# The FP4 feed-forward net, from a loop of one sequence a turn to an unrolled pipeline of three sequences

## The edit

Only the FP4 phase is changed. The loop is unrolled, and each engine gets an order of its own; a step in it carries a lag of 0, 1 or 2, so that in one turn an engine works on three sequences. Every tile's signal is a semaphore of its own. Three pieces of work move or change:

- the normalisation of the input goes from VectorE (four operations of 128 columns) to GpSimd (two of 512 columns);
- ScalarE makes the rounding constant in two operations instead of one, and VectorE's two fused operations become plain additions and subtractions;
- the subtraction for the hidden values goes from VectorE to GpSimd (`rounded`).

The core of the diff:

```diff
-B_AHEAD = ("stats", "normalise", "quotient", "x_exponent", "x_round", "turn_in", "first_gate")
-B_ORDER = [("stats",), ("gate", 2), ("normalise",), ("quotient",), ("gate", 3), ("x_exponent",), ("exponent", 0),
-           ("exponent", 1), ("x_round",), ("exponent", 2), ("exponent", 3), ("round", 0), ("round", 1),
-           ("turn_in",), ("turn_h", 0), ("round", 2), ("round", 3), ("first_gate", 0), ("turn_h", 1),
-           ("first_gate", 1), ("down", 0), ("turn_h", 2), ("down", 1), ("turn_h", 3), ("down", 2), ("down", 3),
-           ("add",)]
-
-
-def b_turns(eng, steps):
-    take(B_ORDER, B_AHEAD, steps, None, (0,))
-    with eng.Fori(0, B - 1) as i:
-        take(B_ORDER, B_AHEAD, steps, (i,), (i + 1,))
-    take(B_ORDER, B_AHEAD, steps, (B - 1,), None)
+B_TENSOR_ORDER = [(1, "gate", 0), (2, "turn_h", 3), (2, "turn_h", 2), (2, "turn_h", 1), (2, "turn_h", 0),
+                  (2, "down"), (0, "turn_in"), (0, "gate", 2), (0, "gate", 3), (0, "gate", 1)]
+B_VECTOR_ORDER = [(0, "stats"), (2, "summed", 3), (2, "exponent", 0), (2, "summed", 2), (1, "silu", 2),
+                  (1, "silu", 3), (1, "hidden", 2), (1, "hidden", 3), (1, "maxima", 2), (1, "silu", 1),
+                  (0, "x_maxima"), (1, "hidden", 1), (0, "x_reciprocal"), (1, "maxima", 3), (1, "maxima", 1),
+                  (1, "silu", 0), (2, "summed", 0), (0, "x_exponent"), (1, "hidden", 0), (1, "reciprocal", 1),
+                  (1, "reciprocal", 2), (1, "reciprocal", 3), (0, "x_rounded"), (1, "exponent", 1),
+                  (1, "maxima", 0), (1, "exponent", 3), (1, "exponent", 2), (1, "reciprocal", 0), (1, "summed", 1),
+                  (2, "add")]
+B_SCALAR_ORDER = [(2, "step", 0), (1, "gate", 1), (1, "gate", 0), (0, "x_step"), (2, "turn_h", 3),
+                  (2, "turn_h", 1), (2, "turn_h", 2), (2, "turn_h", 0), (1, "step", 1), (0, "turn_in"),
+                  (1, "step", 3), (1, "step", 2), (0, "gate", 2), (0, "gate", 3)]
+B_POOL_ORDER = [(0, "deviation"), (0, "normalise"), (2, "rounded", 3), (2, "rounded", 2), (2, "scaled", 2),
+                (0, "x_scales"), (0, "x_quotient"), (2, "scaled", 3), (2, "rounded", 0), (1, "scales", 2),
+                (2, "scaled", 0), (1, "quotient", 1), (1, "quotient", 2), (1, "quotient", 3), (1, "scales", 3),
+                (0, "x_scaled"), (1, "quotient", 0), (1, "rounded", 1), (1, "scales", 1), (1, "scales", 0),
+                (1, "scaled", 1)]
+B_BANK = {("gate", 0): 2, ("turn_h", 3): 3, ("turn_h", 2): 4, ("turn_h", 1): 0, ("turn_h", 0): 7, ("down",): 6,
+        ("turn_in",): 1, ("gate", 2): 4, ("gate", 3): 2, ("gate", 1): 6}
 
 
...
-    ln = Stats(sb, sem, "b", g)
-    V = sb("b_v", [P, L])
-    XS = sb("b_xs", [P, 3, L // BLK])
-    XW = sb("b_xw", [P, 6, L])
+    BN, AG, RR = sb("b_bn", [P, TL, 6]), sb("b_ag", [P, TL, 2]), sb("b_rr", [P, 2, TL])
+    BIG = sb("b_big", [P, 1])
+    V = sb("b_v", [P, TL, D])
+    XS = sb("b_xs", [P, 4, L // BLK])
+    XW = sb("b_xw", [P, 7, L])
...
-                v.wait_ge(ln.ready.sem, ln.ready.at(i))
-                v.wait_ge(x_n.sem, x_n.prior(i))
                 for t in range(TL):
-                    v.tensor_scalar(V[:, t * P:(t + 1) * P], tile2(X, i * TL + t), ln.mean(t), ln.scale(t),
-                                    ALU.subtract, ALU.mult).then_inc(v_ready.sem, 1)
-                v.wait_ge(v_ready.sem, v_ready.at(i, TL - 1))
-                v.wait_ge(x_scale.sem, x_scale.prior(i))
-                v.tensor_reduce(XS[:, 0, :], blocks(V[:]), AX.X, ALU.max, apply_absolute_value=True)\
-                    .then_inc(x_max.sem, 1)
+                    v.bn_stats(BN[:, t, :], X[:, i * TL + t, :]).then_inc(bn.sem, 1)
+                v.wait_ge(bn.sem, bn.at(i))
+                for t in range(TL):
+                    v.bn_aggr(AG[:, t, :], BN[:, t, :]).then_inc(ag_ready.sem, 1)
+
+            def x_maxima(i):
+                v.wait_ge(v_ready.sem, v_ready.at(i))
+                v.tensor_reduce(XS[:, 0, :], blocks(V[:].rearrange("p t d -> p (t d)")), AX.X, ALU.max,
+                                apply_absolute_value=True).then_inc(x_max.sem, 1)
+
+            def x_reciprocal(i):
                 v.wait_ge(x_max.sem, x_max.at(i))
-                v.tensor_scalar(XS[:, 1, :], XS[:, 0, :], SIXTH_UP, TINY, ALU.mult, ALU.max).then_inc(x_rec.sem, 1)
-                v.wait_ge(x_rec.sem, x_rec.at(i, 0))
-                v.reciprocal(XS[:, 1, :], XS[:, 1, :]).then_inc(x_rec.sem, 1)
+                v.tensor_scalar(XS[:, 3, :], XS[:, 0, :], SIXTH_UP, TINY, ALU.mult, ALU.max).then_inc(x_floor.sem, 1)
+                v.wait_ge(x_floor.sem, x_floor.at(i))
+                v.reciprocal(XS[:, 1, :], XS[:, 3, :]).then_inc(x_rec.sem, 1)
 
             def x_exponent(i):
                 v.wait_ge(x_n.sem, x_n.at(i))
...
  
             def x_rounded(i):
-                v.wait_ge(x_r.sem, x_r.at(i))
-                v.scalar_tensor_tensor(XW[:, 3, :], XW[:, 2, :], MAGIC, XW[:, 0, :], ALU.add,
-                                       ALU.add).then_inc(x_round.sem, 1)
-                v.wait_ge(x_round.sem, x_round.at(i, 0))
-                v.wait_ge(x_q.sem, x_q.prior(i))
-                v.scalar_tensor_tensor(XW[:, 4, :], XW[:, 2, :], MAGIC, XW[:, 3, :], ALU.add, ALU.subtract,
-                                       reverse1=True).then_inc(x_round.sem, 1)
-
+                v.wait_ge(x_big.sem, x_big.at(i))
+                v.tensor_tensor(XW[:, 4, :], XW[:, 3, :], XW[:, 0, :], ALU.add).then_inc(x_sum.sem, 1)
+                v.wait_ge(x_sum.sem, x_sum.at(i))
+                v.tensor_tensor(XW[:, 5, :], XW[:, 4, :], XW[:, 3, :], ALU.subtract).then_inc(x_round.sem, 1)
+
+            def silu(i, t):
+                v.wait_ge(g_th[t].sem, g_th[t].at(i))
+                v.scalar_tensor_tensor(GU[:, t, :], TH[:, t, :], 1.0, banks[:, B_BANK["gate", t], 0:FF0], ALU.add,
+                                       ALU.mult).then_inc(g_silu[t].sem, 1)
+
+            def hidden(i, t):
+                v.wait_ge(g_silu[t].sem, g_silu[t].at(i))
+                v.scalar_tensor_tensor(HH[:, t, :], GU[:, t, :], 0.5, banks[:, B_BANK["gate", t] + 1, 0:FF0], ALU.mult,
+                                       ALU.mult).then_inc(h_ready[t].sem, 1)
+
...
-            def rounded(i, t):
-                v.wait_ge(h_r.sem, h_r.at(i, t))
-                v.scalar_tensor_tensor(HW[:, t, 3, :], HW[:, t, 2, :], MAGIC, HW[:, t, 0, :], ALU.add,
-                                       ALU.add).then_inc(h_round.sem, 1)
-                v.wait_ge(h_round.sem, h_round.at(i, 2 * t))
-                v.scalar_tensor_tensor(HW[:, t, 3, :], HW[:, t, 2, :], MAGIC, HW[:, t, 3, :], ALU.add,
-                                       ALU.subtract, reverse1=True).then_inc(h_round.sem, 1)
...
+            def summed(i, t):
...
+                v.tensor_tensor(HW[:, t, 4, :], HW[:, t, 3, :], HW[:, t, 0, :], ALU.add).then_inc(h_sum[t].sem, 1)
...
+            p.memset(BIG[:], MAGIC).then_inc(filled, 1)
+
+            def deviation(i):
+                p.wait_ge(ag_ready.sem, ag_ready.at(i))
+                p.tensor_scalar(RR[:, 0, :], AG[:, :, 1], EPS, None, ALU.add).then_inc(rr_eps.sem, 1)
+                p.wait_ge(rr_eps.sem, rr_eps.at(i))
+                p.tensor_tensor(RR[:, 1, :], RR[:, 0, :], mhalf[:, 0:TL], ALU.pow).then_inc(rr_ready.sem, 1)
+
+            def normalise(i):
+                p.wait_ge(rr_ready.sem, rr_ready.at(i))
+                p.tensor_tensor(V[:], sequence(i), bc(AG[:, :, 0], D), ALU.subtract).then_inc(centred.sem, 1)
+                p.wait_ge(centred.sem, centred.at(i))
+                p.wait_ge(rr_ready.sem, rr_ready.at(i))
+                p.tensor_tensor(V[:], V[:], bc(RR[:, 1, :], D), ALU.mult).then_inc(v_ready.sem, 1)
+
...
+            def rounded(i, t):
+                p.wait_ge(h_sum[t].sem, h_sum[t].at(i))
+                p.tensor_tensor(HW[:, t, 4, :], HW[:, t, 4, :], HW[:, t, 3, :], ALU.subtract).then_inc(h_round[t].sem, 1)
 
...
+            def step(i, t):
+                a.wait_ge(h_e[t].sem, h_e[t].at(i))
+                a.activation(HW[:, t, 2, :], HW[:, t, 1, :], ACT.Relu, bias=g["magic"][:, 0:1], scale=MAGIC)\
+                    .then_inc(h_r[t].sem, 1)
+                a.wait_ge(h_r[t].sem, h_r[t].at(i))
+                a.activation(HW[:, t, 3, :], HW[:, t, 2, :], ACT.Identity, bias=BIG[:, 0:1]).then_inc(h_big[t].sem, 1)
...
             def gate(i, t):
-                pe.wait_ge(xt_ready.sem, xt_ready.at(i))
-                if t >= 2:
-                    pe.wait_ge(h_ready.sem, h_ready.at(i, t - 2))
-                else:
-                    pe.wait_ge(h_ready.sem, h_ready.prior(i, t + 2))
+                if t == 0:
+                    pe.wait_ge(h_ready[3].sem, h_ready[3].at(i))
+                elif t == 1:
+                    if i >= 2:
+                        pe.wait_ge(x_out.sem, x_out.at(i - 2))
+                elif t == 2:
+                    pe.wait_ge(xt_ready.sem, xt_ready.at(i))
                 for half in range(2):
```

(166 more changed lines are left out.)

41 lines of the change are left out of this document (14 added, 27 removed).

## What the kernel has to compute

```python
def fp4_quant_dequant(x):
    shape = x.shape
    xb = x.reshape(shape[:-1] + (shape[-1] // BLOCK, BLOCK))   # BLOCK = 16
    scale = jnp.max(jnp.abs(xb), axis=-1, keepdims=True) / 6.0
    scale = jnp.maximum(scale, jnp.float32(1e-12))
    xn = xb / scale
    idx = jnp.searchsorted(_MID, jnp.abs(xn))
    q = _GRID[idx] * jnp.sign(xn) * scale
    return q.reshape(shape)

def fp4_linear(x, w):
    xq = fp4_quant_dequant(x)
    wq = fp4_quant_dequant(w)
    return jnp.einsum('bsk,nk->bsn', xq, wq)

gate = fp4_linear(x, w_gate)      # 128 -> 352
y = fp4_linear(x, w_up)           # 128 -> 352
h = jax.nn.silu(gate) * y
return fp4_linear(h, w_down)      # 352 -> 128
```

## Where the time went without the edit

| | us |
|---|---|
| median of three runs | 1717.43 (1715.86 to 1717.93) |
| profiled execution, its own time | 1714.61 |
| its span | 1712.9 |
| PE busy | 1338.3 (78%) |
| DVE (VectorE) busy | 1180.6 (69%) |
| POOL (GpSimd) busy | 1057.1 (62%) |
| ACT (ScalarE) busy | 884.3 (52%) |

### One profiled run, no edit

The page is one execution under the profiler, slowest core; times in us unless marked ns, Lnnn a source line. Parts: engine busy times, 40 slices in busy tenths (PEclk is TensorE's granted clock), DMA queues, the critical chain, the costliest instruction groups (busy, mean ns, idle before and its releaser), DMA issues. The chain is left out here.

```text
span 1712.9 us, 38179 instructions
## 1 busy us (share of the span) xinstructions
PE 1338.3 (78%) x15421; PEld 923.1 (54%) x15421; DVE 1180.6 (69%) x2766; ACT 884.3 (52%) x1543; POOL 1057.1 (62%) x1070
## 2 busy tenths in 40 slices
PE   2788788344552378888889569999999999999986
PEld 1566556223432245555555236666666666666664
DVE  2888888598885266776777256777777777777753
ACT  2666565123231045665656345666666666666652
POOL 3888876154445244564564377777777777777760
PEclk8799899667776689999999889999999999999999
DMA  3000000000000111111110200000000000000000
GB/s 105 1 1 1 1 1 1 0 0 0 0 0 2 38 36 37 38 38 38 38 37 16 81 2 5 5 6 5 5 6 5 6 5 5 11 11 11 12 11 23
DMA packets 34775, 27.66 MB, mean 16 GB/s; under 512 B 15025, under 2 KB 32626, under 8 KB 34610
## 3 DMA queue, kind: packets, MB, share of 16 engines
q1 hardware_dynamic: 34610, 25.34, 4.8%
HBM read 8.02 MB, written 2.10 MB: 6 GB/s over the span
## 5 line engine op out<-in xcount | busy, mean ns | idle before, releaser
L2087 POOL TENSOR_TENSOR d_ss<-d_ss,mhalf 128x16 f32<-128x16 f32 x64 | 187.6, 2931 | 5.3
L1347 ACT ACTIVATE c_pt<-banks 128x512 f32<-128x512 f32 x256 | 141.7, 603 | 66.8 <-PE banks L1640 66.5
L1542 PE MATMUL banks<-c_ks,c_qs 128*128 128x384 bf16 (+3 forms) x512 | 123.1, 315 | 61.6 <-DMA c_qs<-c_part 57.6
L2092 POOL TENSOR_TENSOR d_qa<-d_qa,d_qb 128x1024 f32<-128x1024 f32 x64 | 150.5, 2362 | 0.0
L1479 POOL TENSOR_SCALAR_AFFINE_SELECT c_pt<-c_pt 128x384 f32<-128x384 f32 x128 | 66.7, 521 | 131.4 <-ACT c_pt L1347 131.4
L2279 PE MATMUL banks<-d_wq,d_ht 128*128 128x512 f32 x256 | 128.8, 628 | 16.5 <-DVE d_qb L1968 9.6
L431 POOL TENSOR_TENSOR a_yh<-a_yh,a_tp 128x511 f32<-128x511 f32 (+2 forms) x96 | 115.9, 1213 | 20.3 <-ACT a_tp L483 15.1
L2098 POOL TENSOR_TENSOR d_qn<-d_qa,d_ss 128x1024 f32<-128x1024 f32 x64 | 121.7, 1902 | 2.3
L1206 DVE TENSOR_REDUCE c_mx<-banks 128x2 f32<-128x1024 f32 x64 | 78.1, 1221 | 64.7 <-PE banks L1543 63.7
L2164 ACT ACTIVATE d_sq<-banks 128x1024 f32<-128x1024 f32 x64 | 65.6, 1025 | 104.1 <-PE banks L2279 104.1
L1979 DVE TENSOR_REDUCE d_ss<-d_sq 128x16 f32<-128x1024 f32 x64 | 77.7, 1215 | 47.6 <-ACT d_sq L2164 47.6
(11 more groups left out here) (295 smaller groups left out, 4219.7 us busy)
## 6 DMA issues: line engine op xcount, KB each, us to landing
c_qs<-c_part SPq DMA_DIRECT2D x96, 64.0 KB
c_ks<-c_part SPq DMA_DIRECT2D x192, 32.0 KB
out<-x SPq DMA_DIRECT2D x8, 256.0 KB, 2.6
d_hs<-y SPq DMA_DIRECT2D x64, 31.8 KB
d_w<-in_d_w SPq DMA_DIRECT2D x2, 857.0 KB, 10.3
d_wq<-in_d_wq SPq DMA_DIRECT2D x2, 832.0 KB, 6.3
c_qs<-c_mhl SPq DMA_DIRECT2D x64, 4.0 KB
d_hs<-y SPq DMA_DIRECT2D x48, 0.2 KB
```

Of the source, the lines that this page charges most:

```text
L1347: last = a.activation(PT[:, slot, block_at:block_at + 512], banks[:, at, :], ACT.Exp)
L1542: pe.matmul(to, q[:, t * P:(t + 1) * P], key[:, 2 * pair + j, 0:(t + 1) * P], start=True, stop=False)
L2087: p.tensor_tensor(SS[:, 2, t, :], SS[:, 1, t, :], g["mhalf"][:, 0:2 * H2], ALU.pow)\
L2092: p.tensor_tensor(QA[:, t % 2, :], QA[:, t % 2, :], QB[:, t % 2, :], ALU.add)\
```

## Timing with the edit

Change in run time: -1.5%.

The kernel after takes 1689.83 us (median of four runs, 1687.77 to 1692.79) against 1716.64 us (four runs, 1715.58 to 1717.93): a ratio of 0.9845, 95% interval 0.9827 to 0.9863, or 26.8 us less.

A forecast was written before the change was run, and what follows sets the result against it. The prediction took VectorE to bound the FP4 loop before, at 90%. Filling, a partial turn, six turns and emptying (16 + 18 + 6 x 21 + 26) gave 186 us, about 20 us gained: 1697 us, range 1679 to 1712.

The forecast's parts named there:

- What bounds the kernel: FP4 phase loop before the change: VectorE bounds it, busy 21.4 of 23.7 us a sequence, 90%.
- The loads of the moved work: FP4 phase, per turn: VectorE falls from 21.4 to about 16.4 us, GpSimd rises from 11.6 to 17.3 us.
- A turn of 21 us: FP4 phase, full turn: about 21 us, estimated between 17.3 and 23.7, from GpSimd-VectorE hold-ups and TensorE's chain.
- the floor of 17.3 us: FP4 phase, shortest possible turn: GpSimd's new load of 11.6 + 3.5 + 2.2 us; not expected to be reached.
- The sum of the phase: FP4 phase: 16 + 18 + 6 x 21 + 26 = 186 us, a gain of about 20 us.
- The time to the first silu: Start of the FP4 phase: filling the pipeline up to the first silu costs about 16 us.
- The turn without its third part: FP4 phase, between filling and emptying the pipeline: a turn lacking its third part takes about 18 us.
- The six turns behind it: FP4 phase, full turns: six of about 21 us each.
- Emptying: End of the FP4 phase: emptying the pipeline costs about 26 us.
- The other phases keep their times: Outside the FP4 phase: no change in time, so nothing was added to the forecast.
- The strongest way to the other side: FP4 phase: exclusion or order waits make turns 25.5 us, the phase 213, the kernel 1725; chance of slower 0.06.

## Looking back

### Why the forecast held, and what it had wrong

**The main cause is the new pipeline, not the moved work.** The kernel became 26.8 us faster; 19.5 us of the 21.8 us between the two spans lie in the FP4 phase, which went from 205.6 to 186.1 us. With the new pipeline and the moved work back on VectorE the phase took 188.7 us, 16.9 us less than before, and the kernel had a ratio of 0.9882 (0.9849 to 0.9915), or 23.1 us less. With the moved work in the old loop (the rounding of the input left as it was) the phase took 230.3 us, 24.7 us more than before, at a ratio of 1.0128. In that kernel VectorE stood idle for 3.0 us a turn until GpSimd had normalised the input and 4.2 us for the tanh. In the pipeline VectorE has work of another sequence to do meanwhile: with the moved work back on it, it was busy 98% of a turn. Which part of the pipeline gives the gain (the order of each engine, the unrolling, the semaphore of each tile, the banks, the constant made in two operations) stays open. On top of it the move is worth 188.7 - 186.1 = 2.6 us of the phase, by one profiled execution each, and the intervals of the two ratios overlap, so that gain is not shown clear of noise. A settled full turn is the same with it and without it (20.5 and 20.47 us); the kernel without the move loses its 2.6 us in its first full turns, of which the first took 23.0 us and not 20.6, from one reciprocal deviation on GpSimd to the next.

**What bounds the kernel: VectorE before.** Right: it was busy 85.44 of 94.90 us of four turns. With the pipeline and the moved work back on it, it reaches 20.06 of 20.47 us.

**The loads of the moved work.** VectorE was to fall from 21.4 to 16.4 us a turn and GpSimd to rise from 11.6 to 17.3. VectorE fell to only 19.2 us on the mean of four turns, GpSimd rose to 18.5. This term was mis-sized: the durations of before were subtracted, and what was left on VectorE was not priced again under a GpSimd that is nearly always busy. The mask of the hidden values' exponent took 0.48 us on the mean before and 0.69 after; GpSimd's first product of the hidden values 0.80 before and 1.05 after. When VectorE's rounding was replaced by one-input copies, its busy time was 16.3 us and GpSimd's 16.7. The Trainium skill (GPSIMD Engine Reference, section 1, Specifications) says that GpSimd's way into SBUF is shared with VectorE and contended by VectorE's operations with two SBUF inputs or in a two-port mode; the traces agree: the subtraction of 512 columns took 1.16 us beside GpSimd's products and the one-input copy 0.69 us.

**A turn of 21 us, above the floor of 17.3 us, for two reasons.** The turn measured 20.5 us, and both reasons are there; what the forecast didn't say is that they don't add up: either alone gives about the same turn. The first was that GpSimd and VectorE hold each other up. The second was TensorE's chain (turn the hidden values, down, turn the input, gate) at a granted clock of about three quarters. In the kernel after, some turns have down products of 4.6 to 4.75 us and last 20.6 us, others have 2.94 us and last 20.5 us: TensorE stands idle 6.85 us instead of 5.2 before it turns the hidden values, and GpSimd and VectorE are left as the limit. Take the first away alone, by one-input copies in place of VectorE's rounding, and the turn stays at 20.42 us with down products of 5.49 us. Take one GpSimd operation of 1.04 us a turn away, and the phase gains only 0.7 us, with down products of 5.25 to 5.49 us. With the first gone and 14 more matmuls a turn on TensorE, it is 18.1 to 18.5 us from one sequence's down products to the next's where they take 2.94 us, and 19.1 to 19.2 us where they take 5.22 or 5.30; the phase is 11.4 us shorter than without the matmuls. So with both limits gone a turn comes within 0.8 to 1.2 us of the floor of 17.3 us. What the lower clock costs in the kernel after is read from its own two kinds of turns, in one execution: 0.1 us. The same matmuls added to the kernel after left its down products at 5.49 us in five turns, so they told nothing more.

**The sum of the phase: 186 us, and 186.1 measured, that close by luck.** The time to the first silu was put at 16 us and is 17.1 (323.27 to 340.42). The turn without its third part was put at 18 us; from the first silu of the first sequence to that of the second it is 17.7 (to 358.15). The six turns behind it were put at 126 us and took 122.4 (to 480.56), 20.4 each. Emptying was put at 26 us and took 28.8 (to 509.34); VectorE stood idle for 10.0 us of it before the last addition, until the last down products were done, which took 5.01 us there. Two terms were 3.9 us too small together, the two others 3.9 us too large.

**The other phases keep their times.** Their code did, their times not quite. The two profiled spans differ by 21.8 us, 2.3 more than the phase, and the medians by 26.8. The next phase, which has no changed instruction, took 446.2 us before and 442.5 after (529.6 to 975.8 and 510.7 to 953.2); with the unmoved work in the pipeline 443.5, in the loop with the moved work 453.1. In the third stretch of 30 us of that phase the granted clock was 0.73 with either loop and 0.78 or 0.83 with the pipelines. Why is not settled; no run isolates it. The rest of the 26.8 us is spread between executions: the profiled execution after is the slowest of its four (1692.79 us), and the profiled one before, at 1714.61 us, is faster than all four timed ones (lowest 1715.58). So the forecast of 1697 us was 7 us above the measured time for what lies outside the FP4 phase, where it had put nothing, and not for the phase.

**The strongest way to the other side**, turns of 25.5 us because the fixed orders make engines wait, did not come in the kernel after; with the moved work in the old loop a turn took 27.3 us.

### What to carry to other kernels

Price a move of work and a new pipeline separately: the move alone made the kernel 1.3% slower, the pipeline alone 1.2% faster, and the move on top of it gained 2.6 us of a 189 us phase, which is not clear of noise. Check a forecast term by term, even where its sum comes out: here errors of 3.9 us either way cancelled. When an engine is relieved, price what stays on it again at the durations it has while the other engine is busy. Where one relief moves nothing, look for a second chain of the same length, and compare turns in which one operation has different durations before calling it the limit.

### What the runs showed of the hardware

- A VectorE addition or subtraction of two SBUF inputs that starts during a GpSimd product seems to wait for the product's end, as an estimate from one turn of the kernel after, at 430.8 us. The first of the three products ended at 431.62 and the second at 432.81 us. The addition of 512 columns had started 0.47 us before the first end and the subtraction 0.61 us before the second, and yet each ended 0.55 us behind it; with GpSimd idle each took 0.69 us. GpSimd loses too: 3.17 us for three products beside VectorE's two-input work, 2.28 us beside one-input copies.
- TensorE was at the lower of its two levels (1.2 instead of 2.4 GHz) for most or all of the down products in some full turns and at the higher in others with the same work around them: 4.6 to 4.75 us in three turns of the kernel after (mean granted clock 0.62 in the one at 412.26 us) and 2.94 us in three (0.99), 5.25 to 5.49 us in all full turns with one GpSimd operation less (0.50). The Trainium skill (TensorE: Matmul & The Clock Gate, section What's actually happening) says that the lower level is the default and that activity releases it; the traces show both levels, and a fall behind work as well as behind idling. In the kernel after, TensorE had stood idle for 6.85 us before it turned the hidden values at 0.50. With 14 more matmuls a turn, right behind the gate products, it stood idle for 1.6 us, took up the turn of the hidden values at 1.00, and fell to 0.50 before the down products, which took 5.49 us in five turns.
